# Decoder layer on eight cores: one instruction for two PSUM banks, two weight transfers for four, roundings on three engines, new orders

## What was changed

- `exps` covers a pair of heads, two banks, in one ScalarE instruction, and the GpSimd mask the four diagonal blocks of a pair: 32 and 16 instructions instead of 64 and 32. A bank is freed by the instruction of its pair.
- The projections of q and k of self attention, which lie in two banks, are drained by one ScalarE copy and one VectorE subtraction (4 each instead of 8), so both lie in one tensor. The values of self attention are drained two tiles at a time (2 instead of 4).
- The q and k weight halves of the same columns come in one transfer of 256 KB: two transfers instead of four, in 2 KB rows.
- `round` may be on ScalarE, VectorE or GpSimd: VectorE rounds sq0 and x1, GpSimd ctx0.
- The order tables of all engines and the banks are new. In the table of GpSimd the low part of sk0 now comes ahead of the constants; x_in and the other blocks are loaded in the order of before.

```diff
 ScalarE table, up to the first exps
-round.x0.0 round.sq0.0 round.sk0.0 round.sq1.0 round.sk1.0 round.x1.0 project.sk0.0 project.sq0.0 round.sv.0
-project.sq0.1 project.sk0.1 stack.sq0.1 round.ck.0 stack.sk0.1 stack.sq0.3 project.sq1.0 stack.sk0.2
-project.sk1.0 stack.sk0.3 round.ctx1.0 round.ctx0.0 project.sq1.1 maxima.s0.0 project.sk1.1 stack.sk1.0
-stack.sq1.0 stack.sk1.1.2.3 exps.s0.1.0.3.2 maxima.s0.1 exps.s0.4.5.7.6 round.cv.0 stack.sq1.2 value.sv.1
+round.x0.0 round.sk0.0 round.sk1.0 round.sq1.0 project.s0.0 round.sv.0 project.s0.1 stack.sq0.1 stack.sk0.0
+project.s1.0 stack.sk0.3.2 stack.sq0.2.3 stack.sk1.1.0 round.cq.0 project.s1.1 maxima.s0.0 stack.sq1.1.0
+stack.sk1.2.3 exps.s0.0.1.2 stack.sq1.2 maxima.s0.1 round.ck.0 round.cv.0 exps.s0.3 round.ctx1.0
 VectorE table, start
-const.clear.0.1 roundlo.x0.0 roundlo.sk0.0 roundlo.x1.0 project.sk0.0 project.sq0.0 const.copies.0
+const.clear.0 roundlo.x0.0 round.sq0.0 roundlo.sq0.0 const.clear.1 roundlo.sk1.0 roundlo.sq1.0 round.x1.0
+roundlo.x1.0 project.s0.0 const.copies.0 project.s0.1 stack.sq0.0 stack.sk0.1 project.s1.0 scores.s0.0.1.2.3
 GpSimd table, start
-const.select.0 ones.cv.0 roundlo.sq0.0 roundlo.sq1.0 roundlo.sk1.0 const.mask.0 roundlo.ctx1.0 roundlo.ctx0.0
+roundlo.sk0.0 const.select.0 const.mask.0 roundlo.sv.0 round.ctx0.0 roundlo.ctx0.0 exps.s0.1 ones.sv.0
 TensorE table, start
-project.s0.0@01 project2.s0.0 project.s0.1@23 project2.s0.1 stack.sq0.0@45 stack.sk0.0@67 project.s1.0@01
-stack.sq0.1@23 project2.s1.0 scores.s0.0@45 stack.sk0.1@67 scores.s0.1@23 scores.s0.2@45 scores.s0.3@67
+project.s0.0@01 project2.s0.0 project.s0.1@23 project2.s0.1 project.s1.0@45 stack.sq0.0@67 stack.sk0.0@01
+project2.s1.0 stack.sk0.1@23 scores.s0.0@67 stack.sq0.1@01 scores.s0.1@45 stack.sk1.0@23 scores.s0.2@67
...
 transfers
-            for name in ("x0", "sq0", "sk0"):
-                load(name)
-            for name in ("sq1", "sk1", "x1", "sv", "ck", "ctx0", "ctx1", "cv"):
+            for name in ("x0", "qk0", "qk1", "x1", "sv", "ck", "ctx0", "ctx1", "cv"):
 ring of probs, a slot for each pair of heads now
-def probs_slot(what, h):
-    return (2 * EXP_PAIRS.index(("exps", what, h // 2)) + h % 2) % PROBS
+def probs_slot(what, pair):
+    return 2 * EXP_PAIRS.index(("exps", what, pair)) % PROBS
 TensorE, freeing of banks
                     if kind == "exps":
-                        for wait in ended(pe, "act", ("exps", what, 2 * n + at)):
+                        for wait in ended(pe, "act", ("exps", what, n)):
 ScalarE
-                    dst, src = projected[what[1]][0][:, int(what[2]), n, :], bank_of(step)[:, 0:SEQ]
...
-                        ins = nc.scalar.copy(dst, src)
+                        ins = nc.scalar.copy(projected_parts[0][:, :, int(what[1]), n, :], two_banks(step)[:, :, 0:SEQ])
...
-                    nc.scalar.activation(probs[:, slot, 0:width], bank_of(step)[:, 0:width], ACT.Exp,
+                    nc.scalar.activation(probs[:, slot:slot + 2, 0:width], two_banks(step)[:, :, 0:width], ACT.Exp,
 VectorE
+                if kind == "round":
+                    for wait in landed(dve, transfer_of(what)):
+                        dve.wait_ge(*wait)
+                    nc.vector.tensor_copy(both_parts(what)[0], raw(what)).then_inc(sem["rounded_high_dve"], 1)
...
-                        ins = nc.vector.tensor_tensor(low, src, high.bitcast(f32), ALU.subtract)
+                        ins = nc.vector.tensor_tensor(low, two_banks(step)[:, :, 0:SEQ], high.bitcast(f32), ALU.subtract)
 GpSimd
-                    on_diagonal = probs[:, probs_slot(what, n), :].rearrange("p (a b) -> p a b", a=2)[:, :, 0:P]
+                    on_diagonal = probs[:, slot:slot + 2, :].rearrange("p h (a b) -> p (h a) b", a=2)[:, :, 0:P]
-                                            pattern=[[0, 2], [1, P]], channel_multiplier=-1).then_inc(sem["masked"], 1)
+                                            pattern=[[0, 4], [1, P]], channel_multiplier=-1).then_inc(sem["masked"], 1)
```

More of the change, by code:

```diff
@@ L55 @@
[L55 to L74, removed]
@@ L75 @@
-        chunk.1.3@34 down.0.4 chunk2.1.3.2 chunk.1.4@67 down.0.5 chunk.1.5@34 chunk2.1.4.5 down.1.0@15
-        down.1.1.2.3.4.5
+        project.s0.0@01 project2.s0.0 project.s0.1@23 project2.s0.1 project.s1.0@45 stack.sq0.0@67 stack.sk0.0@01
+        project2.s1.0 stack.sk0.1@23 scores.s0.0@67 stack.sq0.1@01 scores.s0.1@45 stack.sk1.0@23 scores.s0.2@67
+        scores.s0.3@01 project.s1.1@45 scores.s0.4@23 project2.s1.1 scores.s0.5@67 maxima.s0.0@01 stack.sq1.0@23
+        scores.s0.6@01 stack.sk1.1@45 scores.s0.7@67 scores.s1.0@23 exps.s0.0@01 exps.s0.1@45 scores.s1.1@67
@@ new lines @@
+        exps.s0.2@01 stack.sq1.1@23 scores.s1.2@45 maxima.s0.1@67 scores.s1.3@01 value.sv.0@23 scores.s1.4@67
+        exps.s0.3@45 value2.sv.0 scores.s1.5@01 exps.s0.4@45 exps.s0.5@67 weigh.s0.0@2 weigh.s0.1 exps.s0.6@34
+        scores.s1.6@01 exps.s0.7@56 weigh.s0.2@7 normalise.s0.0@23 maxima.s1.0@01 weigh.s0.3 scores.s1.7@45
+        turn.s0.0@23 normalise.s0.1@67 project.ck0.0@01 output.s0.0@23 turn.s0.1@45 output.s0.1 exps.s1.0@67
+        output.s0.2 exps.s1.1@45 output.s0.3 project2.ck0.0 value.sv.1@67 exps.s1.2@45 maxima.s1.1@23 value2.sv.1
@@ new lines @@
+        transpose.x1.1@45 transpose.x1.0@23 exps.s1.3@67 stack.ck0.0@01 stack.ck0.1@45 project.cq0.0@23 exps.s1.4@67
+        exps.s1.5@01 project2.cq0.0 weigh.s1.0@4 weigh.s1.1 exps.s1.6@56 stack.cq0.0@27 exps.s1.7@01 normalise.s1.0@34
+        weigh.s1.2@5 scores.c0.0@67 weigh.s1.3 scores.c0.1@01 stack.cq0.1@23 turn.s1.0@67 normalise.s1.1@45
+        scores.c0.2@67 output.s1.0@01 turn.s1.1@45 scores.c0.3@23 output.s1.1.2 scores.c0.4@45 output.s1.3
+        maxima.c0.0@67 project.ck1.0@23 project2.ck1.0 exps.c0.0@67 value.cv.0@45 transpose.x1.3@01 value2.cv.0
@@ new lines @@
+        transpose.x1.2@67 exps.c0.1@23 scores.c0.5@01 exps.c0.2@45 project.cq1.0@67 scores.c0.6@23 project2.cq1.0
+        scores.c0.7@01 stack.ck1.0@45 stack.cq1.0@23 stack.ck1.1@67 stack.cq1.1@45 maxima.c0.1@01 scores.c1.0@23
+        exps.c0.3@67 scores.c1.1@01 scores.c1.2@45 weigh.c0.0@2 exps.c0.4@67 scores.c1.3@01 weigh.c0.1 scores.c1.4@34
+        exps.c0.5@56 scores.c1.5@01 value.cv.1@27 maxima.c1.0@56 exps.c0.6@34 value2.cv.1 exps.c0.7@56
+        normalise.c0.0@01 scores.c1.6@34 weigh.c0.2@2 exps.c1.0@56 scores.c1.7@01 exps.c1.1@34 weigh.c0.3
@@ new lines @@
+        maxima.c1.1@56 exps.c1.2@01 exps.c1.3@34 weigh.c1.0@7 turn.c0.0@56 normalise.c0.1@01 weigh.c1.1 exps.c1.4@23
+        output.c0.0@45 turn.c0.1@01 exps.c1.5@67 output.c0.1 exps.c1.6@23 output.c0.2 normalise.c1.0@01 exps.c1.7@67
+        output.c0.3 weigh.c1.2@2 weigh.c1.3 turn.c1.0@01 normalise.c1.1@67 transpose.x2.0@34 output.c1.0@25
+        turn.c1.1@01 transpose.x2.1@67 output.c1.1.2.3 chunk.0.0@01 chunk.0.1@67 chunk2.0.0 chunk.0.2@34 chunk2.0.1.2
+        chunk.0.3@25 transpose.x2.3@01 chunk.0.4@67 chunk2.0.3 transpose.x2.2@34 chunk.0.5@01 chunk2.0.4.5 down.0.0@34
@@ L87 @@
[L87 to L91, removed]
@@ L92 @@
-        split.1.3.2 gate.1.4.5 split.1.4.5
+        round.x0.0 round.sk0.0 round.sk1.0 round.sq1.0 project.s0.0 round.sv.0 project.s0.1 stack.sq0.1 stack.sk0.0
+        project.s1.0 stack.sk0.3.2 stack.sq0.2.3 stack.sk1.1.0 round.cq.0 project.s1.1 maxima.s0.0 stack.sq1.1.0
+        stack.sk1.2.3 exps.s0.0.1.2 stack.sq1.2 maxima.s0.1 round.ck.0 round.cv.0 exps.s0.3 round.ctx1.0
+        exps.s0.4.5.6.7 unweigh.s0.1 maxima.s1.0 turn.s0.0.1 exps.s1.0.1 project.ck0.1.0 exps.s1.2 maxima.s1.1
+        value.sv.1 transpose.x1.1.0 exps.s1.3 stack.ck0.0.2 exps.s1.4 project.cq0.1.0 exps.s1.5.6.7 unweigh.s1.1
@@ new lines @@
+        turn.s1.0 stack.cq0.3.2 turn.s1.1 maxima.c0.0 project.ck1.0.1 exps.c0.0 transpose.x1.3.2 exps.c0.1.2
+        project.cq1.0.1 stack.ck1.0.1 stack.cq1.0.1 stack.ck1.3 maxima.c0.1 stack.cq1.2 exps.c0.3.4 unweigh.c0.0
+        exps.c0.5 maxima.c1.0 exps.c0.6.7 exps.c1.0.1 maxima.c1.1 exps.c1.2.3.4.5.6.7 unweigh.c1.1 table.silu.0
+        turn.c1.1 transpose.x2.1.0 gate.0.0.1.2 transpose.x2.3 split.0.2.1.0 gate.0.3 transpose.x2.2 gate.0.5.4
+        split.0.5.3.4 gate.1.0.2 split.1.0.2 gate.1.1.3 split.1.1 gate.1.4 split.1.3 gate.1.5 split.1.4.5
@@ L100 @@
[L100 to L104, removed]
@@ new lines @@
+        normalise.s1.0 scores.c0.0.1 normalise.s1.1 scores.c0.2.3.4 output.s1.1.0 stats.s1.1.0 norm.s1.1 project.ck1.0
+        norm.s1.0 project.ck1.1 transpose.x1.3 value.cv.0.1 transpose.x1.2 scores.c0.5.6 project.cq1.0.1 scores.c0.7
+        stack.ck1.2 stack.cq1.3 scores.c1.0.1.2.3.4.5 value.cv.3.2 normalise.c0.0 scores.c1.6.7 unweigh.c0.1 turn.c0.0
+        normalise.c0.1 unweigh.c1.0 turn.c0.1 normalise.c1.0 output.c0.0.1 stats.c0.0.1 norm.c0.0 turn.c1.0 norm.c0.1
+        normalise.c1.1 transpose.x2.1.0 output.c1.1.0 stats.c1.1.0 norm.c1.1 up.0.0.1 norm.c1.0 up.0.2 transpose.x2.3
@@ L109 @@
```

(99 more changed lines are left out.)

29 lines of the change are left out of this document (10 added, 19 removed).

## The computation

```python
# x, ctx: (16, 256, 256); 16 heads of 16; hidden 768
def self_attention(x, w_qkv, w_o):
    q, k, v = heads_of(x @ w_qkv)
    scores = where(causal, q @ k.T / sqrt(256), -1e30)
    return (softmax(scores) @ v).merged() @ w_o
def cross_attention(x, ctx, Wq, bq, Wk, bk, Wv, bv, Wo, bo):
    q, k, v = x @ Wq.T + bq, ctx @ Wk.T + bk, ctx @ Wv.T + bv   # by heads
    return (softmax(q @ k.T / 4) @ v).merged() @ Wo.T + bo
def ffn(x, w_gate, w_up, w_down):                               # weights / 127
    return (silu(x @ w_gate.T) * (x @ w_up.T)) @ w_down.T
x = layernorm(x + self_attention(x, ...))
x = layernorm(x + cross_attention(x, ctx, ...))
x = layernorm(x + ffn(x, ...))
```

## The kernel as it stood

| | before |
|---|---|
| median time | 119.96 us (3 runs: 119.95, 119.96, 122.0) |
| profiled execution, time / span | 118.88 us / 117.2 us |
| TensorE matmul busy | 102.4 us, 87% |
| VectorE busy | 89.2 us, 76% (189 instructions) |
| ScalarE busy | 74.5 us, 64% (168 instructions) |
| GpSimd busy | 41.8 us, 36% (81 instructions) |
| chain that ended last | PE 56%, DVE 21%, ACT 7%, issue 4%, POOL 4%, DMA 4% |
| of it `probs` on ScalarE (L818), `neg_max` on VectorE (L927) | 4%, 8% |

### Its profile

The page is one execution under the profiler, slowest core; times in us unless marked ns, Lnnn a source line. Parts: engine busy times, 40 slices in busy tenths (PEclk is TensorE's granted clock), DMA queues, the critical chain, the costliest instruction groups (busy, mean ns, idle before and its releaser), DMA issues.

```text
span 117.2 us, 3454 instructions; the slowest of 8 cores (116.2 to 117.2 us)
## 1 busy us (share of the span) xinstructions
PE 102.4 (87%) x1419; PEld 82.8 (71%) x1419; DVE 89.2 (76%) x189; ACT 74.5 (64%) x168; POOL 41.8 (36%) x81
## 2 busy tenths in 40 slices
PE   6978977989999979999978889799999997999900
PEld 2357967969678859668777675558756996999900
DVE  4406999999897688489898999995298479656891
ACT  4437882996852498953488697967987537347400
POOL 2736019446891058990040000000044028005821
PEclk9999999999999999999999999999999999999995
DMA  2889970000000000099600000000000000000022
GB/s 76 195 197 319 317 243 4 8 0 3 6 3 3 8 3 3 6 281 294 236 3 0 6 0 3 0 8 0 8 0 0 6 0 0 6 0 3 3 90 90
DMA packets 3792, 7.11 MB, mean 61 GB/s; under 512 B 512, under 2 KB 2112, under 8 KB 3648
## 3 DMA queue, kind: packets, MB, share of 16 engines
q1 hardware_dynamic: 3488, 4.53, 13.1%
q0 software_dynamic: 288, 2.36, 6.2%
HBM read 6.29 MB, written 0.52 MB: 58 GB/s over the span
## 4 chain that ended last, share of the span: by engine, by line
PE 56%; DVE 21%; ACT 7%; issue 4%; POOL 4%; DMA 4%; SPq 1%; POOLq 1%
PE psum L507 17%; PE psum L673 11%; DVE neg_max L927 8%; PE psum L725 5%; PE psum L516 4%; PE psum L616 4%; PE psum L596 4%; ACT probs L818 4%; DMA probs<-halves_dram 4%; PE psum L652 3%; PE psum L739 3%; PE psum L655 2%; DVE r L999 2%; DVE bn L986 1%; POOL rstd_y L1069 1%
## 5 line engine op out<-in xcount | busy, mean ns | idle before, releaser
L927 DVE TENSOR_REDUCE neg_max<-psum 128x6 f32<-128x768 f32 (+1 forms) x32 | 34.0, 1087 | 1.1 <-PE psum L616 0.5
L818 ACT ACTIVATE probs<-psum 128x384 f32<-128x384 f32 (+1 forms) x64 | 30.8, 547 | 3.8 <-PE psum L655 2.9
L1069 POOL TENSOR_TENSOR rstd_x<-spread_x,half 128x1 f32<-128x1 f32 x8 | 4.9, 613 | 39.9 <-DVE spread_x L988 39.9
L1079 POOL TENSOR_SCALAR_AFFINE_SELECT probs<-probs 128x256 f32<-128x256 f32 x32 | 12.6, 422 | 5.4 <-ACT probs L818 5.3
L1073 POOL TENSOR_TENSOR stack_ck<-hidden,stack_q 128x256 fp32r<-128x256 f32 x7 | 5.1, 735 | 14.0 <-ACT stack_q L833 13.9
L507 PE MATMUL psum<-w_whole,o_turned 64*128 64x256 f32 x64 | 9.9, 390 | 0.1
L829 ACT ACTIVATE x_in<-psum 128x256 f32<-128x256 f32 x12 | 4.4, 385 | 7.5 <-PE psum L725 4.1
L616 PE MATMUL psum<-stack_ck,stack_q 64*128 64x256 f32 x64 | 7.3, 310 | 1.3 <-ACT stack_q L755 0.6
L673 PE MATMUL psum<-probs,values_cv 128*32 128x256 f32 x128 | 8.4, 384 | 0.0
L968 DVE TENSOR_TENSOR hidden<-x_in,psum 128x256 f32<-128x256 f32 x12 | 4.8, 417 | 3.4 <-ACT x_in L829 3.4
L616 PEld LDWEIGHTS psum<-stack_ck,stack_q 64*128 64x128 f32 x64 | 4.8, 185 | 3.4 <-issue 1.6
(11 more groups left out here) (144 smaller groups left out, 300.9 us busy)
## 6 DMA issues: line engine op xcount, KB each, us to landing
gate_up<-gate_up_dram POOLq DMA_DIRECT2D x1, 1536.0 KB, 8.8
down_w<-down_dram POOLq DMA_DIRECT2D x1, 768.0 KB, 11.4
o_un<-x_turned_dram SPq DMA_DIRECT2D x2, 256.0 KB, 4.2
probs<-halves_dram SPq DMA_DIRECT2D x4, 128.0 KB, 3.8
r<-ctx_turned_dram SPq DMA_DIRECT2D x2, 256.0 KB, 7.4
x<-blocks_dram SPq DMA_DIRECT2D x2, 256.0 KB, 8.2
x_in<-x_dram SPq DMA_DIRECT2D x1, 512.0 KB, 9.5
w_whole<-blocks_dram SPq DMA_DIRECT2D x2, 256.0 KB, 9.0
```

What stands on the lines that cost most here:

```text
L818: nc.scalar.activation(probs[:, slot, 0:width], bank_of(step)[:, 0:width], ACT.Exp, scale=CROSS_SCALE if what[0] == "c" else SELF_SCALE).t ...
L927: nc.vector.tensor_reduce(of_both, two_banks(step)[:, :, 0:(512 if what[0] == "c" else 3 * P)] .rearrange("p i (t k) -> p i t k", t=blocks ...
L1069: nc.gpsimd.tensor_tensor(rstds[which][:, t:t + 1], spread[which][:, t:t + 1], half[:], ALU.pow).then_inc(sem["rstd"], 1)
L1079: nc.gpsimd.affine_select(out=on_diagonal, in_=on_diagonal, compare_op=ALU.is_ge, fill=0.0, base=0, pattern=[[0, 2], [1, P]], channel_mult ...
```

## Forecast, written ahead of the run

It took TensorE as the bound (busy 87% of the span, 56% of the chain of waits), ScalarE counting only where exps end a wait. It wrote 119.96 - 0.7 - 1.0 - 0.7 + 0.4 = 118.2 us, range 116.0 to 120.3.

## Measured

Slower: a run takes 3.0% more time than it did.

| | before | changed |
|---|---|---|
| median time | 119.98 us | 123.86 us (123.09 to 125.03, 4 runs) |
| ratio to before | | 1.030 (95%: 1.021 to 1.040) |
| profiled execution, time / span | 118.88 / 117.2 us | 123.32 / 121.6 us |
| spans of the eight cores | 116.2 to 117.2 us | 116.4 to 121.6 us |
| ScalarE instructions, busy | 168, 74.5 us | 129, 71.3 us |

What follows compares the result with a forecast made beforehand.

Steps and rivals of the forecast that it cites:

- the exps: On the chain of waits, about nine exp instructions, 4.6 us: pairing them saves some 0.7 us.
- the front: First projections waiting for weights: second pair of halves ready 1.0 to 1.5 us sooner, VectorE starts sooner; 1.0 us gained.
- one wait of 0.4 us: First logits bank of a pair, freed only when both are read: TensorE waits once where nothing else is queued, 0.4 us.
- new orders: Other orders, in stages where ScalarE's relief keeps banks turning over: 0.7 us gained.
- The strongest way to the other side: Coarser exps stall TensorE in each of four stages by 0.4 us at two places, 3.2 us, giving 120.8 us.
- The saving on ScalarE: Half of 64 exps go, about 162 ns fixed each: ScalarE does 5.2 us less work.
- My 0.9 us for the joined projections and values: Four joined self projections and two joined values save about 0.9 us on ScalarE and VectorE together.

## Afterwards

### Why the prediction was wrong

I forecast 118.2 us, in 116.0 to 120.3, and 123.9 us were measured, 3.0% slower than before. The cause of the slowdown is a collision of transfers: the feed-forward weights were still being loaded when an 8 KB row was sent that TensorE waits for.

**What failed: the sum had no term for the transfers in the middle of the kernel.** I added up the exps, the front, the freed banks and one wait of 0.4 us, all of them engine time. I treated "new orders" as a gain of 0.7 us and did not follow the one step in them that starts a transfer. On the slowest cores GpSimd's table issues the 2.3 MB of feed-forward weights at 50.75 us instead of 47.4 us, while the 8 KB row of maxima of c0 (the first cross-attention stage) is sent at 56.0 instead of 60.0 us. The row then lands into the loads and is usable 5.9 us after its issue, against 1.8 us where nothing is in its way, and the wait stops TensorE for 4.5 us on the slowest core. The runs show it from three sides. With only the loads moved forward by some 8 us the changed kernel took 118.7 us (0.989 of before); with only the loads held back until 81.7 us it took 118.3 us (0.988); and the kernel before, with only its loads moved back, behind the last masks and a step of ScalarE, took 125.7 us (1.048). Taking three steps of TensorE ahead of the wait cut it from 4.5 to 2.4 us on the slowest cores, but opened waits of 0.8 and 1.1 us beside it, and brought only 0.6 us (123.3 us).

**A second loss hangs on the first.** On the slowest core TensorE did nothing from 58 us on, and the granted clock was then 0.50, which is 1.2 GHz, from 61.9 to 68 us. From the end of the wait to the copy of the next row of maxima of c0 it took 11.2 us (61.90 to 73.08), against 9.6 us (58.14 to 67.70) with early loads at full clock: 1.6 us. Core 6 of the changed kernel, whose row was late as well but whose clock held, needed 9.0 us, so the clock is the likely reason. The longer landing is 4.1 us, together 5.7 us; the row was sent 0.4 us sooner, which leaves 5.3 us, and the two spans are 121.6 - 116.3 = 5.3 us apart. The Trainium skill, "TensorE: Matmul & The Clock Gate", section "The HAM clock gate", states that an idle TensorE drops to 1.2 GHz and that only activity brings back 2.4 GHz; these rows agree, with a granted clock of 0.50 behind the idle time and of 0.94 and more from 68 us on.

**The strongest way to the other side was the wrong one.** As the likeliest way to a slower kernel I named stalls of TensorE from the coarser exps, to 120.8 us. With the loads moved away, the pairs run in 118.3 to 118.7 us; exponentiating one head at a time again, with the pair still released as one, took 119.4 us. The release of the banks by pairs was not undone, so its cost of 0.4 us in my sum stays untested.

**The saving on ScalarE was mis-sized.** I took 602 and 492 ns, the mean durations of one exp, fitted 162 ns fixed for each instruction, and counted 5.2 us of work saved. A mean duration is not what an instruction costs in a run of them. The groups before say so: 32 of 602 ns are 19.3 us, but the busy time beside them is 17.2 us (and 13.6 us for the 32 of 492 ns). Busy time over count gives 538 and 425 ns, a line with only 88 ns fixed, and 32 of these are 2.8 us. The busy time of all exps fell from 30.8 to 28.2 us, by 2.6 us, and undoing the pairing alone brought it to 30.1 from 28.2 us: 1.9 us. The Trainium skill, "ScalarE: Activation LUTs", section "What ACT_TABLE_LOAD costs", states that back-to-back instructions overlap by about 93 ns; the group agrees roughly, (19.3 - 17.2) / 32 = 66 ns on the average of all, not all of which follow one another. In time the pairing was worth about 0.4 us (0.992 against 0.989 of before, both with early loads, with overlapping intervals), where I had 0.7 us. My 0.9 us for the joined projections and values counted six instructions, but the change removes ten (four on ScalarE, four on VectorE, two for the values); neither entered the sum.

**The front gave the time forecast, but not by the step forecast.** At the start of the kernel I counted 1.0 us for the second pair of weight halves (those of q and k of self attention) being ready 1.0 to 1.5 us sooner. The gain is there at the first row of maxima of s0, the first self-attention stage, which was copied at 19.9 us before and at 18.9 us in the changed kernel (19.0 us with early loads), on the mean of the cores. But the last low part of those halves was done at 8.5 us before, at 8.2 us in the changed kernel and at 8.6 us with early loads, so the halves themselves were ready 0.4 us sooner at best. That the size came out is partly luck. The transfers do matter in the new order: with four again and everything else of the change (and early loads), the last low part was done at 9.0 us, the row copied at 19.9 us, and the kernel took 120.1 us, 1.000 of before, against 0.989: 1.1% or 1.3 us. So the roundings on three engines, the joined copies and the new orders, with four transfers, brought nothing that these runs can tell from zero; they were not undone one by one, and two transfers were not tried in the old order. Of the 0.7 us that I had counted for other orders, in stages where a relieved ScalarE frees banks sooner, nothing is to be seen.

**The sum itself was added up wrongly.** 119.96 - 0.7 - 1.0 - 0.7 + 0.4 is 117.96 us, and I wrote 118.2. Without the collision the total was close, 118.3 and 118.7 us measured, but with errors that cancel: the transfers were worth more than I had, the exps less and the orders nothing. The mistake was to price a new order by what its engines do and not by what its transfers meet.

### What to carry to other kernels

When steps move, list every transfer that a waiting engine needs and every large one that is issued apart from it, and compare the landing of the large one with the issue of the small one: before, the margin was 59.97 - 59.5 = 0.5 us by the landing, and 2 us from the end of the traffic at 58 us, and a reordering of a few microseconds breaks either. Issue bulk loads into the longest stretch between two such small transfers, or behind the last of them. Filling a wait with other work does not pay for a late transfer when that work waits in its turn. And price instructions that follow one another by the group's busy time over its count, not by the mean duration of one: here that gives 2.8 us for the 32 exps saved, where 1.9 to 2.6 us were measured and I had 5.2 us.
